# The up projection of the last MLP as three products of high and low parts

### Which function is being tuned?

```python
def _adaln(x, c, lw, lb, gw, gb, bw, bb):
    g = (c @ gw + gb)[:, None, :]
    bt = (c @ bw + bb)[:, None, :]
    return _ln(x, lw, lb) * (1.0 + g) + bt
...
ffn_in = _adaln(x, cond, ln2_w, ln2_b, g2_w, g2_b, b2_w, b2_b)
h = jax.nn.gelu(ffn_in @ ff_w1 + ff_b1, approximate=False)   # ff_w1: 128 x 512
x = h @ ff_w2 + ff_b2 + x                                     # ff_w2: 512 x 128
```

### What does the change do?

Two halves of the free buffer `w_part[0]["q", "hi"]` become the high and low part of the last up projection's weights. Near the end of the second rotary stage ScalarE writes the high part (a copy that rounds to float32r), and VectorE the low part (the difference). In the last MLP VectorE splits `hT` of each sequence in the same way, in two more operations a step. TensorE then computes each of the four 128x128 tiles as three float32r matmuls that accumulate into the same PSUM region, each with the 128 columns of one sequence moving, where one fp32 matmul stood.

```diff
+        last_w1 = {"hi": w_part[0]["q", "hi"][:, 0:FF1], "lo": w_part[0]["q", "hi"][:, FF1:2 * FF1]}
...
 # ScalarE, rotary stages, end of a step
+                    if st["s"] == STAGES - 2 and isinstance(b, int) and b == NB - 4:
+                        act.wait_ge(ld_w[STAGES - 1], DMA_INC * len(load_order[STAGES - 1]))
+                        act.activation(last_w1["hi"], W["L1_xcond_ff_w1"], ACT.Copy).then_inc(w1_parted, 1)
...
 # VectorE, rotary stages, end of a step
+                    if st["s"] == STAGES - 2 and isinstance(b, int) and b == NB - 4:
+                        dve.wait_ge(w1_parted, 1)
+                        dve.tensor_tensor(last_w1["lo"], W["L1_xcond_ff_w1"], last_w1["hi"].bitcast(F32),
+                                          ALU.subtract).then_inc(w1_parted, 1)
...
 # VectorE, MLP stages, end of a step
                     gated(b, par)
+                    if not st["gated"] and off(st, b, 2):
+                        hidden_input_parts(off(st, b, 2)[1], par)
+
+                def hidden_input_parts(b, par):
+
+                    dve.wait_ge(h_ready, b + (first + 1))
+                    dve.tensor_copy(h_part["hi"][:, par, :], hT[:, par, :]).then_inc(last_parts, 1)
+                    dve.wait_ge(last_parts, b * 2 + 1)
+                    dve.tensor_tensor(h_part["lo"][:, par, :], hT[:, par, :], h_part["hi"][:, par, :].bitcast(F32),
+                                      ALU.subtract).then_inc(last_parts, 1)
 
                 for b in range(3):
                     layer_norm(st, b, b % 2)
+                    if b and not st["gated"]:
+                        hidden_input_parts(b - 1, b - 1)
...
 # TensorE, MLP stages, up projection
+                        if not st["gated"]:
+                            pe.wait_ge(last_parts, b * 2 + 2)
                         for i in range(FT):
                             col = (half * FT + i) * P
-                            last = pe.matmul(bank[bk + par][:, i * N:(i + 1) * N], st["w1"][:, col:col + P],
-                                             hT[:, par, :], start=True, stop=True)
+                            if st["gated"]:
+                                last = pe.matmul(bank[bk + par][:, i * N:(i + 1) * N], st["w1"][:, col:col + P],
+                                                 hT[:, par, :], start=True, stop=True)
+                            else:
+                                last = product(bank[bk + par][:, i * N:(i + 1) * N],
+                                               {part: w[:, col:col + P] for part, w in last_w1.items()},
+                                               {part: h[:, par, :] for part, h in h_part.items()})
...
 # TensorE, start of an MLP stage
                 pe.wait_ge(ld_w[st["s"]], DMA_INC * len(load_order[st["s"]]))
+                if not st["gated"]:
+                    pe.wait_ge(w1_parted, 2)
```

More of the change, by code:

```diff
@@ L168, in two_blocks_kernel @@
         rstd_step = sem("rstd_step")
+        w1_parted, last_parts = sem("w1_parted"), sem("last_parts")
         rqk_ready, mul_done, add_done = sem("rqk_ready"), sem("mul_done"), sem("add_done")
```

### What does the profiler show before the change?

How to read it: one execution, slowest core, us unless ns; L and a number is a source line. 1 busy time by engine, 2 the same in 40 slices (tenths; PEclk the granted TensorE clock), 3 DMA queues, 4 the chain that set the end, 5 groups by cost and what they waited for, 6 DMA issues and landing times.

```text
span 3533.9 us, 126943 instructions
## 1 busy us (share of the span) xinstructions
PE 3429.8 (97%) x43541; PEld 3080.9 (87%) x43541; DVE 2510.6 (71%) x7586; ACT 2772.6 (78%) x11217; POOL 1984.6 (56%) x1929
## 2 busy tenths in 40 slices
PE   7999999999999999998998999999999999999989
PEld 6888888888888888887987999999999999999989
DVE  5666666666666666666997888888888888888732
ACT  5777777777777777775556888888888888888867
POOL 2444444443333333333448888888888777777832
PEclk9999999999999999999999999999999999999999
DMA  6000000000000000000000000000000000000001
GB/s 150 1 0 0 0 0 0 0 1 26 1 0 0 0 0 0 0 0 22 0 4 4 1 0 0 0 0 0 1 3 2 0 0 0 0 0 0 2 15 34
DMA packets 32990, 23.48 MB, mean 7 GB/s; under 512 B 13088, under 2 KB 29408, under 8 KB 32864
## 3 DMA queue, kind: packets, MB, share of 16 engines
q1 hardware_dynamic: 32863, 21.81, 2.5%
HBM read 17.61 MB, written 4.19 MB: 6 GB/s over the span
## 4 chain that ended last, share of the span: by engine, by line
PE 87%; DVE 6%; issue 4%; ACT 1%; DVEq 1%; POOL 1%; SPq 0%; DMA 0%; ACTq 0%; POOLq 0%
PE bank L1115 14%; PE bank L1116 10%; PE bank L1117 10%; PE bank L1177 7%; PE bank L1292 7%; PE bank L1325 7%; PE bank L1186 7%; PE bank L1334 6%; PE bank L1150 6%; PE bank L1311 5%; PE bank L1163 3%; PE bank L1396 2%; PE bank L1388 2%; DVE kT L1060 1%; PE bank L1108 1%
## 5 line engine op out<-in xcount | busy, mean ns | idle before, releaser
L417 POOL TENSOR_TENSOR probs<-probs,inv_sum 128x1024 f32<-128x1024 f32 (+1 forms) x256 | 472.2, 1844 | 724.0 <-DVE inv_sum L886 724.0
L563 ACT ACTIVATE probs<-bank,neg_max 128x128 f32<-128x128 f32 (+1 forms) x2048 | 718.1, 381 | 24.3 <-DVE neg_max L879 18.6
L659 ACT ACTIVATE probs<-bank,neg_max 128x128 f32<-128x128 f32 (+1 forms) x2048 | 717.6, 384 | 2.3 <-DVE neg_max L984 2.3
L458 POOL TENSOR_TENSOR probs<-probs,inv_sum 128x1024 f32<-128x1024 f32 (+1 forms) x256 | 472.2, 1845 | 157.5 <-DVE inv_sum L992 157.5
L659 ACT ACTIVATION_READ_ACCUMULATOR probs<-bank,neg_max 128x1 f32 x2048 | 466.3, 228 | 0.0
L563 ACT ACTIVATION_READ_ACCUMULATOR probs<-bank,neg_max 128x1 f32 x2048 | 458.2, 224 | 0.0
L448 POOL TENSOR_TENSOR qT<-times_cos,times_sin 128x512 f32<-128x512 f32 x256 | 324.2, 1287 | 135.1 <-DVE times_sin L978 135.1
L977 DVE TENSOR_TENSOR times_cos<-bank,rot_cos 128x512 f32<-128x512 f32 (+1 forms) x512 | 345.6, 675 | 8.8 <-POOL qT L448 6.0
L978 DVE TENSOR_TENSOR times_sin<-bank,rot_sin 128x512 f32<-128x512 f32 (+1 forms) x512 | 345.0, 674 | 0.0
L984 DVE TENSOR_REDUCE neg_max<-bank 128x4 f32<-128x512 f32 (+1 forms) x512 | 340.4, 666 | 5.0 <-PE bank L1292 5.0
L1115 PE MATMUL bank<-h_hi,w_q_hi 128*128 128x256 f32 x1024 | 314.3, 307 | 29.1 <-DVE c_lo L838 14.1
(11 more groups left out here) (136 smaller groups left out, 9606.4 us busy)
## 6 DMA issues: line engine op xcount, KB each, us to landing
out<-x_all SPq DMA_DIRECT2D x64, 64.0 KB, 1.5
ctx_all<-in_ctx SPq DMA_DIRECT2D x1, 2880.0 KB, 35.2
times_cos<-in_L_xcond_q SPq DMA_DIRECT2D x2, 512.0 KB, 5.4
w_o<-in_L_xcond_o_w SPq DMA_DIRECT2D x2, 512.0 KB, 13.1
w<-in_L_xcond_ff_w SPq DMA_DIRECT2D x3, 256.0 KB, 3.1
x_all<-in_x SPq DMA_DIRECT2D x1, 512.0 KB, 4.0
times_sin<-in_L_xcond_k SPq DMA_DIRECT2D x1, 512.0 KB, 5.8
probsT_upper<-in_L_xcond_v SPq DMA_DIRECT2D x1, 512.0 KB, 6.7
```

The costliest lines, as they stand in the source:

```text
L417: pool.tensor_tensor(pg, pg, r, ALU.mult).then_inc(p_ready, 1)
L458: pool.tensor_tensor(pg, pg, r, ALU.mult).then_inc(rp_ready, 1)
L563: last = act.activation(probs[:, g, i, 0:nk], bank[g % 2][:, i * nk:(i + 1) * nk], ACT.Exp, bias=neg_max[:, par, h:h + 1], accum_out=row_s ...
L659: last = act.activation(probs[:, g, i, 0:nk], bank[g][:, i * nk:(i + 1) * nk], ACT.Exp, bias=neg_max[:, par, at:at + 1], accum_out=row_sum ...
```

### What were the times without the change?

| | |
|---|---|
| median of 2 runs | 3532.49 us (3531.78 to 3533.21) |
| the profiled execution | 3535.68 us, span 3533.9 us |
| TensorE busy over the span | 3429.8 us (97%) |
| VectorE, ScalarE, GpSimd busy over the span | 71%, 78%, 56% |
| 3450 to 3500 us, inside the last MLP, 50 us: TensorE busy | 50.00 us |
| the same stretch: ScalarE, VectorE, GpSimd busy | 37.47, 15.95, 11.40 us |
| the same stretch: granted clock of TensorE, share of full speed | 1.00 |

### What was expected?

The prediction took TensorE to bound the last MLP, where the change acts. It added 115 us for the products and 2 us for the splits to 3532 us, making 3649 us, 8 times in 10 between 3526 and 3662.

### What happened to the run time?

Run time went up by 0.84%.

| | before | after |
|---|---|---|
| median of 2 runs each | 3532.49 us | 3562.66 us (3561.32 to 3564.01) |
| ratio, 95% interval | | 1.0084 (1.006 to 1.0108) |
| the profiled execution, span | 3533.9 us | 3559.3 us |
| first up projection of the last MLP starts at | 3401.52 us | 3403.06 us |
| 3450 to 3500 us, clock 1.00: records of TensorE | 428 | 456 |

The kernel became 0.84% slower: more than the measurement is uncertain, but within 2%.

The account below looks back on a forecast made before the run.

Parts of the forecast that it names:

- TensorE sets the pace of the last MLP: Last MLP: TensorE bounds it at 2.03 us a step; ScalarE needs 1.14 us; changed TensorE time is paid on 64 steps.
- four fp32 products leave eight records and twelve float32r products would stand in their place: Up projection of the last MLP: eight records in 0.90 us before, 0.112 us each; twelve products of rounded parts after.
- a float32r product of 128 columns would take two periods: Last MLP's up projection, the reading taken as likeliest: 24 x 0.112 = 2.69 us a step, 115 us more in all.
- The second of its three readings: Last MLP's up projection: no record's period falls below 0.112 us; 1.34 us a step, 28 us more, 3562 us.
- The strongest way to another end: Last MLP's up projection: rate per column holds at 128 columns, weight loads keep up; 3520 us, not slower; no separate chance given.
- the splits cost some 2 us: Weight split on ScalarE and VectorE, some 2 us if exposed; two short VectorE operations a step on an engine two thirds idle.

### Why was the prediction wrong?

The main cause of the loss: in the last MLP TensorE needs one period of about 0.112 us for every record with 128x128 weights of 4 bytes, and the change puts twelve records where eight stood. The period is the load of the 128 weight columns: with 64 weight columns and the same 128 moving columns it fell to 0.06 us; with 64 moving columns and the same weights it did not fall (0.21 us against 0.21 us, both at half clock). The records of the loads got shorter by as much, from 192 to 136 ns on average. With one of the three products left out, eight records again, the kernel took 3539.0 us instead of 3562.7.

The Trainium skill, "TensorE: Matmul & The Clock Gate", section "LDWEIGHTS (loading the stationary operand)", puts a weight load at its number of columns divided by 1.2, in ns, whatever the rows. An estimate by that is 107 ns for 128 columns and 53 ns for 64. The traces agree within 5% for 128 columns at full clock (0.112 us). The 0.06 us with 64 weight columns is 13% above, and may be the pace of the 128 moving columns instead, which by the wide products of the attention stages is 0.058 us. At half clock 128 weight columns took 0.21 us, so there the measurement decides.

Point by point:

- That TensorE sets the pace of the last MLP, so that its extra time is paid on all 64 steps: right in the main. ScalarE's waits for the up projection's bank grew from 31.8 to 56.6 us while its own work stayed at 73 us. But of the 0.48 us by which the up projection grew, only 0.32 us a step were paid. Before, the 17 records of a step filled 1.90 of its 1.99 us on average; after, 21 records fill the 2.32 us.
- That four fp32 products leave eight records and twelve float32r products would stand in their place, on the path: right.
- That a float32r product of 128 columns would take two periods, as the fp32 products of 128 columns do, 24 x 0.112 = 2.69 us a step and 115 us in all: wrong, and this is the step that failed. A product took one record and one period: 1.38 us a step, 0.48 us more than before and not 1.79 us. The forecast of 3649 us and of a loss over 2% hung on it.
- The second of its three readings, that the period can't fall below 0.112 us, gave 28 us more, 3562 us with the 2 us for the splits; 3562.66 us was measured. Its mechanism was right, but that it agrees to a microsecond is partly luck: the steps took some 20 us more and not 28, and the split of the weights and a longer low clock made up most of the rest. The trace of the kernel before spoke for this reading. Full-size records had the same period whether they were fp32 with 128 columns or float32r with 256, and what these have in common is the 128x128 weights, not the type or the width. Two records a product belong to the fp32 type; the forecast took them for a property of the narrow operand.
- The strongest way to another end, the rate per column of the wide products (0.058 us for 128 columns, 3520 us), failed on the same load: 128 columns are too few to cover it.
- That the splits cost some 2 us, if they are exposed at all: they were exposed, and cost 3 to 4 us. With the fp32 products put back and the splits kept the kernel took 3538.6 us against 3534.4, 0.12% (0.02 to 0.21%). In the profiles VectorE loses 3.3 us where the weights are split, 2.63 of them in a wait for ScalarE, and the last MLP's own steps are no longer. The two operations a step on VectorE cost nothing that shows.

The sum that holds: four more records a step are 4 x 0.112 x 64 = 29 us at most, and the steps show some 20 us, as the steps before held some slack. Between the two profiled spans, 25.4 us apart, the parts are 1.2 us to the first transpose of the last MLP, 4.3 us in its first five steps, which have the four records more and a longer low clock (0.50), 19.0 us in the other 58 and 0.9 us behind the last transpose. The 1.2 us would be 3.3, the cost of the split, but the profile of the changed kernel was 2.2 us ahead before it. With these 2.2 us the parts make 27.6 us; the changed kernel's median lies 28.3 us above the median of 25 runs of the kernel before. Why the clock stayed low longer is not shown.

### What carries over to other kernels?

Count the records and look at what limits one of them before pricing a change of number type: here a record with 128 weight columns cost 0.112 to 0.115 us whether 128 or 256 columns moved, and 0.23 us with 512; at half clock it cost 0.21 us whether 64 or 128 moved. Three float32r products in place of one fp32 product, which is two records, therefore lose by three to two at 128 moving columns. A split of operands for the next stage should be put where the engine that finishes it does not wait for the one that begins it: here that wait was 2.63 of the 3.3 us that the split cost. Another place was not tried.

### What was not expected of the hardware?

With 64 moving columns a record the granted clock stayed at 0.50 (1.2 GHz) through the whole last MLP, from 3400 to 3850 us, though TensorE's records left no gap from 3450 us until the last steps. It had fallen before the stage, as in the kernel before (0.50 from 3395 to 3400 us in both). With 128 columns a record, and with 64 weight columns, it was back at 1.00 within some 15 us of the stage's start. The low clock cost more than the extra records: the kernel took 3853.5 us, where 3649 were expected with the extra records alone and 3562.7 were measured without them. Whether it is the narrow records that keep the clock low, and how, was not tried.
